# attention_2f: value products of four heads at a time on four column tiles, and a third slot for turned probabilities

### Which function is being tuned?

```python
def _attention(x, Wq, Wkva, Wkvb, Wo):
    q = (x @ Wq).reshape(b, t, H, D).transpose(0, 2, 1, 3)
    ckv = x @ Wkva
    kv_latent, k_rope = (ckv[:, :, :R], ckv[:, :, R:])
    kv = (kv_latent @ Wkvb).reshape(b, t, H, NOPE).transpose(0, 2, 1, 3)
...
    v = jnp.concatenate([kv, jnp.zeros_like(k_rope)], axis=-1)
    att = jnp.einsum('bhqd,bhkd->bhqk', q, k) / jnp.sqrt(jnp.float32(D))
    att = jnp.where(mask, att, jnp.float32(-jnp.inf))
    att = jax.nn.softmax(att, axis=-1)
    y = jnp.einsum('bhqk,bhkd->bhqd', att, v)
    y = y.transpose(0, 2, 1, 3).reshape(b, t, H * D)
    return y @ Wo
```

### Which lines change?

The value products are made once per group of two pairs, for four heads on four tiles of 32 columns, instead of once per pair on two tiles. Each instruction keeps its shape; they are issued in turn over four tiles and at every second place in TensorE's order (steps 11, 19, 27, 35 instead of 7, 11, 15, ..., 35). Turned probabilities get a third slot per head, in free parts of `region_c` and `turned`, and the waits of the copies and of `copy_heads` follow the new count.

```diff
--- before.py
+++ after.py
@@ -1450,12 +1450,17 @@
             def rows_of(u):
                 return part(rows2, 2 * S * (u % 4), [P, 2, S]) if u % 4 < 3 else part(turned, 0, [P, 2, S])
 
+            def turned_head(p, j):
+                if p % 3 < 2:
+                    return turned_f[:, 2 * (p % 3) + j, :, :]
+                return part(region_c if j == 0 else turned, T * S, [P, T, S])
+
             def turned_to(u, j):
-                p, t = u // T, u % T
-                return turned_f[:, 2 * (p % 2) + j, 0:t + 1, P * t:P * (t + 1)]
-
-            def o_bank(p):
-                return bank(6 + p // 2 % 2)
+                t = u % T
+                return turned_head(u // T, j)[:, 0:t + 1, P * t:P * (t + 1)]
+
+            def o_bank(g):
+                return bank(6 + g % 2)
 
             with nc.Block() as block:
                 @block.sync
@@ -1529,16 +1534,16 @@
                                                      ident[:, :])
                         mm.then_inc(s.ta if j == 0 else s.tb, 1)
 
-                    def values(p):
-                        pe.wait_ge(s.ca, T * (p + 1))
-                        pe.wait_ge(s.cb, T * (p + 1))
-                        if p >= 4 and p % 2 == 0:
-                            pe.wait_ge(s.on, p // 2 - 1)
+                    def values(g):
+                        pe.wait_ge(s.ca, 2 * T * (g + 1))
+                        pe.wait_ge(s.cb, 2 * T * (g + 1))
+                        if g >= 2:
+                            pe.wait_ge(s.on, g - 1)
                         for k in range(T):
-                            for j in range(2):
-                                lo = 2 * LAT * (2 * (p % 2) + j)
-                                mm = nc.tensor.matmul(o_bank(p)[lo:lo + 2 * LAT, P * k:S], latv[:, k, :],
-                                                      turned_f[:, 2 * (p % 2) + j, k, P * k:S],
+                            for n in range(4):
+                                lo = 2 * LAT * n
+                                mm = nc.tensor.matmul(o_bank(g)[lo:lo + 2 * LAT, P * k:S], latv[:, k, :],
+                                                      turned_head(2 * g + n // 2, n % 2)[:, k, P * k:S],
                                                       start=(k == 0), stop=(k == T - 1), skip_group_check=True)
                         mm.then_inc(s.o, 1)
 
@@ -1548,8 +1553,8 @@
                         if LAG <= step < units + LAG:
                             turn(step - LAG, 0)
                             turn(step - LAG, 1)
-                        if step >= 7 and step % T == 3:
-                            values(step // T - 1)
+                        if step >= 11 and step % (2 * T) == 3:
+                            values(step // (2 * T) - 1)
 
                     pe.wait_ge(s.on, groups)
                     for t in range(T):
@@ -1578,13 +1583,13 @@
 
                     def copy_first(u):
                         act.wait_ge(s.ta, u + 1)
-                        if u >= 2 * T:
-                            act.wait_ge(s.o, u // T - 1)
+                        if u >= 3 * T:
+                            act.wait_ge(s.o, (u // T - 3) // 2 + 1)
                         nc.scalar.activation(turned_to(u, 0), bank(4)[:, 0:keys(u)].rearrange("p (k q) -> p k q", q=P),
                                              ACT.Copy).then_inc(s.ca, 1)
 
                     def copy_heads(g):
-                        act.wait_ge(s.o, 2 * (g + 1))
+                        act.wait_ge(s.o, g + 1)
                         nc.scalar.activation(aot[:, g, :], bank(6 + g % 2), ACT.Copy).then_inc(s.on, 1)
 
                     for step in range(units + 4):
@@ -1618,8 +1623,8 @@
 
                     def copy_second(u):
                         dve.wait_ge(s.tb, u + 1)
-                        if u >= 2 * T:
-                            dve.wait_ge(s.o, u // T - 1)
+                        if u >= 3 * T:
+                            dve.wait_ge(s.o, (u // T - 3) // 2 + 1)
                         nc.vector.tensor_copy(turned_to(u, 1), bank(5)[:, 0:keys(u)].rearrange("p (k q) -> p k q", q=P)).then_inc(s.cb, 1)
 
                     for step in range(units + LAG + 1):
```

### What did one profiled run look like?

The page is one execution under the profiler, slowest core; times in us unless marked ns, Lnnn a source line. Parts: engine busy times, 40 slices in busy tenths (PEclk is TensorE's granted clock), DMA queues, the critical chain, the costliest instruction groups (busy, mean ns, idle before and its releaser), DMA issues. The chain is left out here.

```text
span 2247.9 us, 32196 instructions
## 1 busy us (share of the span) xinstructions
PE 1930.0 (86%) x11205; PEld 1236.8 (55%) x11205; DVE 1219.1 (54%) x3078; ACT 923.9 (41%) x2061; POOL 797.4 (35%) x959
## 2 busy tenths in 40 slices
PE   3369799898969999988979989989888989998689
PEld 3236456555746646655655646656565546655355
DVE  4337746464576636455576636545485446454354
ACT  0025355354532445435543445526442145445121
POOL 0124546353440225454351116545350025454000
PEclk9559899998979999989989999989998999989689
DMA  5020000002021000000103000000203000000030
GB/s 199 31 82 1 1 1 1 1 1 76 1 78 42 6 1 1 1 1 11 66 12 108 1 5 1 1 1 1 76 1 113 6 1 1 1 1 1 0 113 5
DMA packets 32304, 59.09 MB, mean 26 GB/s; under 512 B 6160, under 2 KB 10512, under 8 KB 30992
## 3 DMA queue, kind: packets, MB, share of 16 engines
q1 hardware_dynamic: 32144, 57.03, 7.2%
HBM read 53.86 MB, written 3.16 MB: 25 GB/s over the span
## 5 line engine op out<-in xcount | busy, mean ns | idle before, releaser
L1213 POOL TENSOR_TENSOR rows<-rows,rinv 128x512 f32<-128x512 f32 x256 | 260.7, 1039 | 311.5 <-DVE rinv L1398 311.5
L1393 DVE TENSOR_REDUCE nmax<-psum 128x2 f32<-128x1088 f32 x128 | 165.1, 1290 | 124.4 <-PE psum L1263 124.4
L1354 ACT ACTIVATE rows<-psum,nmax 128x544 f32<-128x544 f32 x256 | 180.3, 709 | 50.7 <-DVE nmax L1393 50.7
L1984 ACT ACTIVATE region_b<-psum 128x512 f32<-128x512 f32 x132 | 78.8, 597 | 255.7 <-PE psum L1931 255.6
L2025 DVE TENSOR_TENSOR region_b<-region_b,psum 128x512 f32<-128x512 f32 x128 | 87.9, 686 | 157.7 <-PE psum L1955 152.9
L1273 PE MATMUL psum<-weights,rows 128*128 128x128 f32 x1024 | 162.5, 281 | 7.2 <-ACT turned L1361 3.7
L1257 PE MATMUL psum<-region_a,region_b 64*128 64x256 f32 x1024 | 160.2, 404 | 9.7 <-ACT rows L1354 6.0
L1955 PEld LDWEIGHTS psum<-region_c,region_b 128*128 128x128 f32 x1024 | 133.8, 192 | 45.0 <-DVE region_b L2028 26.3
L1273 PEld LDWEIGHTS psum<-weights,rows 128*128 128x128 f32 x1024 | 114.8, 148 | 58.7 <-issue 58.7
L1291 PE MATMUL psum<-turned,region_a 128*64 128x256 f32 x1024 | 137.9, 391 | 3.8 <-DVE turned L1404 3.5
L1404 DVE COPY turned<-psum 128x512 f32<-128x512 f32 x128 | 88.5, 691 | 87.9 <-PE psum L1273 87.7
(11 more groups left out here) (439 smaller groups left out, 3816.3 us busy)
## 6 DMA issues: line engine op xcount, KB each, us to landing
region_a<-w_centred SPq DMA_DIRECT2D x32, 258.0 KB, 5.1
region_a<-in_w SPq DMA_DIRECT2D x32, 256.0 KB, 4.6
region_a<-in_eg SPq DMA_DIRECT2D x32, 256.0 KB, 5.8
region_a<-in_eu SPq DMA_DIRECT2D x32, 256.0 KB, 6.0
region_c<-in_weights SPq DMA_DIRECT2D x32, 256.0 KB, 6.7
weights<-in_weights SPq DMA_DIRECT2D x4, 1264.5 KB, 9.4
w_centred<-region_a SPq DMA_DIRECT2D x1, 2064.0 KB, 6.3
region_a<-in_w SPq DMA_DIRECT2D x1, 2048.0 KB, 22.4
```

Source lines behind the costliest of these rows:

```text
L1213: nc.gpsimd.tensor_tensor(row, row, rinv[:, 2 * u + j:2 * u + j + 1].broadcast_to([P, S]), ALU.mult).then_inc(done, 1)
L1354: nc.scalar.activation(heads_of(u, j), scores_of(u, j), ACT.Exp, bias=nmax[:, 2 * u + j:2 * u + j + 1], accum_out=psum_of[:, 2 * u + j:2 * ...
L1393: nc.vector.tensor_reduce(nmax[:, 2 * u:2 * u + 2], both_scores(u), AX.X, ALU.max, negate=True).then_inc(s.mx, 1)
```

### How fast was the old version?

| | us |
|---|---|
| median of 3 runs | 2255.38 (2254.48 to 2256.34) |
| the profiled execution's own time | 2249.72 |
| its span, first to last instruction | 2247.9 |
| TensorE busy in the span | 1930.0 (86%) |
| VectorE busy | 1219.1 (54%) |
| ScalarE busy | 923.9 (41%) |
| GpSimd busy | 797.4 (35%) |

### Faster or slower?

The kernel now needs 0.76% more time.

The kernel after takes 2272.56 us, median of 4 runs (2268.41 to 2276.98), against 2255.43 us before (4 runs): slower by 0.76%, ratio 1.0076, 95% interval 1.0054 to 1.0098. Its profiled execution took 2268.41 us, with a span of 2266.6 us, 18.7 us more than before. That is more than the 17.1 us between the medians, because the traced execution of the kernel before, 2249.72 us, lies 5.7 us under its median, and that of the kernel after 4.2 us under its own.

The account below looks back on a forecast made before the run. It took TensorE (8.30 us) and the ScalarE and VectorE loop (8.42 us) as nearly equal limits of a steady pair. The sum 4 x (1.1 + 0.7 - 0.3) = +6 us gave 2261 us, range 2249 to 2276.

Parts of the forecast that it names:

- the loop of ScalarE and VectorE (exponentials, reciprocal, next row maximum) would keep its length: Steady pairs of heads: the serial loop keeps its 8.4 us, so little of the 38 us saved on TensorE reaches the end.
- The gain of 0.3 us per batch allowed for the first loops: First loops of each batch: the part of the saved TensorE work expected to reach the end, 0.3 us per batch.
- four tiles of 32 columns run side by side: Value products: four column tiles run together as two do, taking 2.35 us of TensorE work out of each second pair.
- the worse rival: Value products: four tiles take twice the time of two, 2.35 us more per drain, some 2280 us; no separate chance given.
- the clock would fall in the drain: End of the stage: without the seventh pair's products, the last turns and products may run slow, 0.7 us lost per batch.
- pairs inside the stage would be hit now and then: Pairs without value products: TensorE idles some 2 us, the clock may halve, not every pair hit; 1.1 us lost per batch.

### Why the forecast had the direction right and the size too small

**The main cause.** The kernel went from 2255.4 to 2272.6 us mainly because TensorE's granted clock fell to 0.50 (1.2 GHz) at the end of this attention stage, once per batch. The change moved the seventh pair's value products away from a place where they cost nothing and kept TensorE busy. Without them it was busy 1.26 of 3.4 us, and then the last turn took 1.97 us instead of 1.09 and the last value products 4.30 us instead of 2.35. Both are on the path, since everything after them waits: 2.8 us per batch, in all 11.5 of the 18.7 us by which the traced executions differ. With these products made once more at their old place, and nothing else altered, the kernel after took 2258.9 us, and the clock no longer fell there; with the products made again in every second pair, 2253.5 us. And the kernel before, which took 2255.7 us beside these runs, took 2268.1 us with most of the seventh pair's products left out: less work, 12 us slower. The third slot alone changed nothing: 2256.2 us.

The forecast was 2261 us, with a range of 2249 to 2276. It had a loss through the clock, in the drain and in the pairs inside the stage, against a small gain in the loops.

**That the loop of ScalarE and VectorE (exponentials, reciprocal, next row maximum) would keep its length** was right. It was argued from the order on VectorE, where the row maximum stands behind the reciprocal and the reciprocal waits for ScalarE. Two pairs in the steady part took 16.74 us before and 16.75 us after, while TensorE, busy without a gap before, now waited 0.28, 0.67 and 0.78 us for ScalarE and VectorE. A TensorE that is full was no sign that it was the limit: here two limits of equal length stood side by side, and relieving one gave next to nothing. The gain of 0.3 us per batch allowed for the first loops measured 0.2 us, from 59.72 to 59.53 us over seven pairs of the first batch.

**That four tiles of 32 columns run side by side** was taken for likely, with their taking twice the time as the worse rival. They do run so: 2.36 us for four heads, 2.35 us for two. The Trainium skill, "TensorE: Matmul & The Clock Gate", Part 3 and the table under "Why this matters for your kernels", says that matmuls whose outputs lie at different multiples of 32 partitions run at once; the trace agrees, by these two numbers.

**That the clock would fall in the drain** (the end of the stage, where the last units are finished) was right, and its size was the step that failed. The forecast put 0.7 us per batch on it, with no working given; 2.8 to 3.0 us were measured. It treated the fall as something that might or might not come and might hit only part of the work, where the rows at hand gave its cost and pointed to its place. The last turn and the last products run on the path, about 1 us and 2.35 us, and the forecast itself doubled the work of a pair at half the clock: that makes about 3 us here (1.09 us became 1.97, and 2.35 became 4.30). At 3 us per batch instead of 0.7 the sum would have come to some 2270 us. The stretch before the fall could have been read off as well. In the kernel before, 5.3 us lie between the start of the seventh pair's products and the last turn (526.24 to 531.55); without these products they hold 1.5 us of turns.

**That pairs inside the stage would be hit now and then** was right in kind, and put at 1.1 us per batch. In the traced execution two pairs were hit, both in the last batch, for 1.2 us each; with the small gains of the others the pairs of that batch lost 2.1 us, where 4.4 us had been put on all four batches. That this term was too large made up for part of the drain's being too small, and that was luck. A stretch as lightly loaded (1.91 us busy in 493.50 to 496.90) passed at the full clock in the first batch, while one with 1.94 us busy was followed by 0.50 in the last, here in the windows of the kernel after:

```profile
493.50:496.90 3.40, 1.91 (x18) 1.30 (x18) 2.06 (x6) 1.94 (x7) 1.81 (x2) 1.00 0.00 0
```

So this part differs from batch to batch. Whether it makes the runs of the kernel after spread over 2268 to 2277 us is not shown: the kernel before spreads as widely, over 2245 to 2263 us.

The Trainium skill, "TensorE: Matmul & The Clock Gate", "HAM oscillation — how this bites in real kernels", describes bursts of matmuls with waits for transfers between them, some 3 to 5 us each, that fall back to the low clock again and again. The trace agrees in that a fall comes back with every drain, but the waits differ: in the drain of the first batch TensorE was busy 1.26 of 3.4 us, none of its waits was longer than 1.15 us, and the clock fell all the same.

**What is left open.** 5.1 us of the 18.7 lie in stages that the change does not touch. One mixture-of-experts stage is 3.0 us longer in the trace after, at a granted clock of 0.92 instead of 0.96. The windows of this stage before, after, and with the last place filled again:

```profile
1066.60:1161.20 94.60, 90.91 (x512) 64.83 (x512) 61.31 (x231) 51.24 (x86) 42.62 (x54) 0.96 0.12 43
```

```profile
1073.20:1170.80 97.60, 94.02 (x512) 66.88 (x512) 60.98 (x232) 51.41 (x86) 42.68 (x54) 0.92 0.12 42
```

```profile
1066.30:1163.70 97.40, 93.89 (x512) 66.73 (x512) 60.99 (x232) 51.23 (x86) 42.62 (x54) 0.92 0.12 43
```

The stage takes the longer time with the last place filled too, in an execution whose span is 2256.3 us, and in the kernel before with only the third slot added it took 97.3 us. The kernel before itself took 97.5 us for the same stage in its first batch, at a clock of 0.93. So these 3 us come and go with the clock between executions, and are not shown to be a cost of the change. In 31 runs the kernel before spread over 2244.6 to 2263.3 us, and its traced execution was among the quick ones, so part of the 5.1 us may be no more than that; this stays open.

### What carries over to other kernels?

Before taking work off a TensorE that looks full, look for a second loop of the same length, and ask what the engine will do in the time that is freed: work off the path may be what holds the clock for the work on it. In a drain, where a chain of other engines sets the pace, price everything that TensorE still does on the path at both clock levels, and try leaving filling work there or making it on purpose. Here 2.3 us of repeated products, at a place where TensorE waited anyway, gave back 2.8 us per batch.

### What did the runs show of the hardware beyond what was expected?

The clock fell in each of the eight drains in which most or all of the seventh pair's products were missing (four of the kernel after, four of the kernel before with them cut), and in none of the other sixteen: four of the kernel before, four of the same with the third slot alone, and eight of the two kernels in which the products were made again. Before the falls TensorE had been busy 1.25 to 1.57 of 3.4 us; where the seventh pair's products were made again at the end alone, it had been busy 1.86 of 3.4 us at the same place of the first batch.

In seven of the eight the clock stayed at 0.50 for 6.8 us and in one for 10.2 us. In the first batch of the kernel after TensorE was busy for 5.95 of these 6.8 us, so the last turn and the last value products were paid wholly at the low level; only the product with `mvo` behind them ran at the full clock again, 3.84 us before and after.

The busy time alone does not tell when the clock falls. When the stage starts, in the kernel before, TensorE was busy 2.07 of 3.4 us and the clock was 0.50 in the next 3.4 us; with the last place filled again it was busy 1.94 of 3.4 us in the second batch's drain and the clock stayed full. What else decides is open. The windows of the kernel before at the start of the stage:

```profile
466.50:469.90 3.40, 2.07 (x20) 1.34 (x20) 1.82 (x5) 2.23 (x8) 1.56 (x2) 1.00 0.02 5
469.90:473.30 3.40, 3.40 (x24) 2.78 (x20) 1.96 (x6) 2.21 (x9) 2.43 (x3) 0.50 0.00 0
```

And those of the kernel with the last place filled again, in the drain of its second batch and after it:

```profile
1046.80:1050.20 3.40, 1.94 (x18) 1.20 (x14) 1.06 (x3) 2.01 (x6) 2.07 (x2) 1.00 0.00 0
1050.20:1057.00 6.80, 5.19 (x55) 3.72 (x56) 1.71 (x5) 1.19 (x2) 0.02 (x1) 1.00 0.01 2
```
